# Graph network on one core: other pairing, buffers and queue order for the sums of transposed x

## The diff under test

Node tiles are now paired by two lists, (2,3), (4,5), (0,8), (1,9), (6,7), in the place of (t, t + 5). Two of five pairs then have neighbouring rows, and their sums are made from the two transposed tiles while both are on chip; for the other three the first tile is fetched again into a buffer of the pair's own, taken from the zone that the products' outputs use at other times. The jobs at which sums are made are others, and most come earlier; at p = 0 of a weight product they stand ahead of VectorE's other work in the step. The stores of the sums go out from ScalarE's queue. In the sync queue the loads of units stand before the loads of weight pairs and before the stores, and at an entry the first units and pairs may come some jobs earlier or later. The row sums of the attention have bank 1 for their own, and outputs of aggregations use four banks in turn, before six. In a step of a weight product ScalarE first makes the casts for coming jobs and then copies the product. The core of the diff:

```diff
+TOP, BOTTOM = (2, 4, 0, 1, 6), (3, 5, 8, 9, 7)
+SUMMED = (0, 1, 4, 2, 3)
...
-    UNIT_LOAD.setdefault(max(_j - 5, _late - 2), []).append(_u)
+    UNIT_LOAD.setdefault(LAST_GATE + (-2, -1, -1, 0, 2)[_u] if _u < NH else max(_j - 5, _late - 2), []).append(_u)
...
-        _gate = JOBS[_before].kind == "gate"
         for _k in range(4):
-            SLAB_AT.setdefault(_before - 2 + _gate, []).append(4 * _P + _k)
+            SLAB_AT.setdefault(_before - 2 + (JOBS[_before].kind == "gate" and _k > 1), []).append(4 * _P + _k)
         for _i in range(2):
-            PAIR_LOAD.setdefault(_before - 4 + _gate, []).append(2 * _P + _i)
+            PAIR_LOAD.setdefault(_before - 4, []).append(2 * _P + _i)
...
-    XPOS[0, _d] = J0[3] + _d + 3 if _d < 8 else LAST_GATE + 2 * _d - 14
+    XPOS[0, _d] = J0[3] + _d + 3 if _d < 7 else LAST_GATE + 2 * _d - 13
...
-S_JOB = [48, 49, 51, 53, 55,
-         AJ[0][6][0], AJ[0][7][0], AJ[0][8][0], SJ[2][0][1], SJ[2][1][0],
-         AJ[1][7][1], AJ[1][8][1], AJ[1][9][1], SJ[4][0][1], SJ[4][1][0],
-         AJ[2][7][1], AJ[2][8][1], AJ[2][9][1], SJ[5][0][1], SJ[5][1][1]]
+S_JOB = [J0[3] + 6, J0[3] + 8, LAST_GATE + 2, LAST_GATE + 4, LAST_GATE + 6,
+         AJ[0][4][0], AJ[0][6][0], AJ[0][8][0], AJ[0][9][0], SJ[2][0][2],
+         AJ[1][5][1], AJ[1][7][1], AJ[1][9][1], SJ[4][0][0], SJ[4][0][4],
+         AJ[2][5][1], AJ[2][7][1], AJ[2][9][1], SJ[5][0][0], SJ[5][1][0]]
 NS = len(S_JOB)
-X1_AT, S_STORE = {}, {}
-S_X = [(0, 1, 0, 1, 0)[n] if n < 5 else 2 * (n % 5 == 1) for n in range(NS)]
-S_O = [S_X[n] if n < 5 else 0 for n in range(NS)]
+X1_AT, S_AT, S_STORE = {}, {}, {}
 for _n, _j in enumerate(S_JOB):
     S_AT.setdefault(_j, []).append(_n)
-    S_STORE.setdefault(_j + 1, []).append(_n)
-    _same = [i for i in range(_n) if S_X[i] == S_X[_n] and i // 5 == _n // 5]
-    X1_AT.setdefault(max(before(_j, 9.0), S_JOB[_same[-1]] + 2 if _same else 0), []).append(_n)
+    S_STORE.setdefault(_j + (JOBS[_j].kind != "gate"), []).append(_n)
+    if _n % NH >= 3:
+        X1_AT.setdefault(before(_j, 14.0) if _n >= NH else J0[3] + 3 + _n % NH, []).append(_n)
...
-LOW_TILE = (2, 1, 0, 2, 1, 0, 2, 1, 2, 0)
+LOW_TILE = [_d % 3 for _d in range(NT)]
...
-    return (5, 0, 1, 2, 3, 4)[YI[j] % 20 % 6]
+    return (2, 3, 4, 0)[YI[j] % 20 % 4]
 
 
 LAST_BANKS = (bank_of(NJ - 1), 1)
+
+
+SUM_BANK = 1
...
-            add(first, j, Group("sum", 6 + job.d % 2, job.d))
+            add(first, j, Group("sum", SUM_BANK, job.d))
...
-                add(after, j, Group("att", 6 + d % 2, d))
+                add(after, j, Group("att", 5 if job.kind == "ag" else 6 + d % 2, d))
...
+                    row(4096, [f"XS{i}" for i in range(4)], [128, 2 * QW], f32),
...
+        def sums_at(n):
+
+            I, i = divmod(n, NH)
+            b = max(i - 2, 0)
+            if b == 0:
+                return I, SUMMED[i], b, mx["X10"], mx["SO0"]
+            return I, SUMMED[i], b, XS[b - 1 + 2 * (I > 0)], XS[b - 1 + 2 * (I == 0)]
+
+        def stored(q, which, n):
+
+            I, i = divmod(n, NH)
+            q.wait_ge(which[max(i - 2, 0)], 16 * (I + 1 if i > 2 else 3 * I + i + 1))
...
-                else:
+                if i == 2 and last.kind == "gate":
                     product(q, LAST_GATE - 1)
-                if i < 3 and JOBS[UJ[35 * w] - 1].kind == "ag":
-                    product(q, AJ[JOBS[UJ[35 * w] - 1].a][NT - 2][0])
+                elif i == 2 and last.kind == "ag":
+                    product(q, AJ[last.a][NT - 2][0])
...
-                I, t = divmod(n, NH)
-                if n == 0:
-                    q.wait_ge(d_ts, 16 * 4)
-                elif n == 1:
-                    q.wait_ge(s_tanh, e_done(LAST_GATE))
-                elif n == 15:
-                    q.wait_ge(d_ts, 16 * 24)
-                same = [i for i in range(n) if S_X[i] == S_X[n]]
-                if same:
-                    q.wait_ge(d_sx[S_X[n]], 16 * len(same))
-                if S_X[n] == 2:
-                    product(q, UJ[35 * (2 * I if I < 3 else 5) - 1])
-                row_stored(q, I, t)
-                sy.dma_start(X1[S_X[n]][:], xt_d[I][t]).then_inc(d_x1[S_X[n]], 16)
-
-            def store_s(n):
-                I, t = divmod(n, NH)
-                q.wait_ge(s_sum4, n + 1)
-                sy.dma_start(s_d[I][t][1], X1[S_X[n]][:]).then_inc(d_sx[S_X[n]], 16)
-                sy.dma_start(s_d[I][t][0], SO[S_O[n]][:]).then_inc(d_so[S_O[n]], 16)
+                I, t, b, wide, _o = sums_at(n)
+                if I == 1:
+                    q.wait_ge(s_tt, TE[X_GROUP[1, 5 + b]])
+                else:
+                    q.wait_ge(s_xo, NT * (I - 1) + 6 + b if I else 2 * b)
+                row_stored(q, I, TOP[t])
+                sy.dma_start(wide[:], xt_d[I][TOP[t]]).then_inc(d_x1[b], 16)
...
-                if j - 1 > LAST_GATE and j - 1 < NJ and JOBS[j - 1].w in SELF and JOBS[j - 1].kind == "sw":
-                    store_own(j - 1)
-                for n in S_STORE.get(j, []):
-                    store_s(n)
-                for m in SUM_STORE.get(j, []):
-                    store_sum(m)
+                for u in UNIT_LOAD.get(j, []):
+                    load_unit(u)
                 for i in PAIR_LOAD.get(j, []):
                     load_pair(i)
-                for u in UNIT_LOAD.get(j, []):
-                    load_unit(u)
                 if j + 2 < NJ and JOBS[j + 2].kind == "ag":
                     load_rows(j + 2)
                 for a, d in AR_LOAD.get(j, []):
                     load_tile(a, d)
                 for n in X1_AT.get(j, []):
                     load_x1(n)
+                if j - 1 > LAST_GATE and j - 1 < NJ and JOBS[j - 1].w in SELF and JOBS[j - 1].kind == "sw":
+                    store_own(j - 1)
+                for m in SUM_STORE.get(j, []):
+                    store_sum(m)
...
+            def store_s(n):
+                I, t, b, wide, other = sums_at(n)
+                q.wait_ge(s_sum4, n + 1)
+                ac.dma_start(s_d[I][t][1], wide[:]).then_inc(d_sx[b], 16)
+                ac.dma_start(s_d[I][t][0], other[:]).then_inc(d_so[b], 16)
...
-                    product(q, LAST_GATE if u == 2 else LAST_GATE - 2)
+                    product(q, LAST_GATE - 2 + u)
                 elif i < 3 and JOBS[UJ[35 * w] - 1].kind == "ag":
-                    a = JOBS[UJ[35 * w] - 1].a
-                    product(q, AJ[a][NT - 1 if i == 2 else NT - 3][0])
-                    if i == 1:
-                        q.wait_ge(d_sx[2], 16 * sum_uses(S_X, 2, NH * INPUT[w] + 1))
+                    product(q, AJ[JOBS[UJ[35 * w] - 1].a][NT - 3 + i][0])
...
+                for n in S_STORE.get(j, []):
+                    store_s(n)
             for j in range(LAST_GATE + 1, NJ):
...
                 if job.kind == "sw":
+                    ahead(j)
                     copied(j)
                 elif job.a == 2:
                     unit_elu(j)
@@ -1785,11 +1802,14 @@
                     turned(i)
                 for l, d in APPLY_AT.get(j, []):
                     apply(l, d)
-                ahead(j)
+                if job.kind == "ag":
+                    ahead(j)
                 if job.kind == "sw":
                     summed(j)
                 elif job.a == 0:
                     relu(j)
+                for n in S_STORE.get(j, []):
+                    store_s(n)
...
-                I, t = divmod(n, NH)
-                a, o, x5 = X1[S_X[n]], SO[S_O[n]], XT[(NT * I + NH + t) % 2][:].rearrange("p k n -> p (k n)")
-                q.wait_ge(s_te, TE[X_GROUP[I, NH + t]])
-                q.wait_ge(d_x1[S_X[n]], 16 * sum_uses(S_X, S_X[n], n))
-                before_ = [i for i in range(n) if S_O[i] == S_O[n]]
-                if before_:
-                    q.wait_ge(d_so[S_O[n]], 16 * len(before_))
-                elif n == 0:
-                    q.wait_ge(d_ts, 16 * 4)
-                if n == 15:
-                    q.wait_ge(d_ts, 16 * 24)
+                I, t, b, w, o = sums_at(n)
+                a, x5 = (XT[(NT * I + rows_[t]) % 2][:].rearrange("p k n -> p (k n)") for rows_ in (TOP, BOTTOM))
+                q.wait_ge(s_te, TE[X_GROUP[I, BOTTOM[t]]])
+                if b:
+                    a = w
+                    q.wait_ge(d_x1[b], 16 * (I + 1))
+                    if I == 0:
+                        q.wait_ge(s_xo, 4 + 2 * b)
+                elif n % NH:
+                    stored_sums(q, n - 1)
+                elif I:
+                    stored_sums(q, n - 3)
+                if n in (0, 15):
+                    q.wait_ge(d_ts, 16 * (24 if n else 4))
                 chain("v", ve.tensor_tensor(o[:, QW:2 * QW], x5[:, 0:QW], x5[:, QW:2 * QW], ALU.add))
                 chain("v", ve.tensor_tensor(o[:, 0:QW], a[:, 0:QW], x5[:, 0:QW], ALU.subtract))
                 mine()
-                chain("v", ve.tensor_tensor(a[:, 0:QW], o[:, QW:2 * QW], a[:, 0:QW], ALU.subtract))
-                mine()
```

(93 more changed lines are left out.)

8 lines of the change are left out of this document (4 added, 4 removed).

## The computation

```python
def block0(x):   # x1 = x @ W1 + b1, then four gated sums over edges
    x1 = x @ W1 + b1
    g = x1
    for k in range(4):
        alpha = tanh(g[col] @ gw[k][:512] + g[row] @ gw[k][512:] + gb[k])
        g = g + segment_sum((dis[row] * dis[col])[:, None] * alpha * g[row], col)
    return concatenate([x1, g], axis=1)
def sage(h, Ws, Wn, b):
    mean = segment_sum(h[src], dst) * deg_inv[:, None]
    return h @ Ws + mean @ Wn + b
def block1(x):   # two layers, each with two weight products
    return sage(relu(sage(x, Ws0, Wn0, b0)), Ws1, Wn1, b1)
def block2(x):   # attention
    h = x @ W2
    e = exp(-leaky_relu((h @ a_l)[src] + (h @ a_r)[dst], 0.1))
    return elu(segment_sum(e[:, None] * h[dst], src) / (segment_sum(e, src)[:, None] + 1e-5))
def block3(x):   # normalised sum
    return relu(segment_sum((x @ W3)[src] * norm[:, None], dst) + b3)
for f in (block0, block1, block2, block3):
    x = layernorm(x + f(x))
```

## The kernel as it stood

| | |
|---|---|
| median of 3 runs | 1536.05 us (1534.73 to 1536.58) |
| time of the profiled execution | 1536.79 us |
| its span | 1535.0 us |
| granted TensorE clock, mean | 0.985 |
| TensorE busy | 1461.9 us, 95% |
| VectorE busy | 1065.9 us, 69% |
| ScalarE busy | 801.6 us, 52% |
| GpSimd busy | 235.4 us, 15% |
| chain that ended last | PE 60%, DVE 13%, DMA 11%, ACT 9% |
| moved | 322.59 MB, mean 210 GB/s |

### Profiler output for the unedited kernel

How to read it: one execution, slowest core, us unless ns; L and a number is a source line. 1 busy time by engine, 2 the same in 40 slices (tenths; PEclk the granted TensorE clock), 3 DMA queues, 4 the chain that set the end, 5 groups by cost and what they waited for, 6 DMA issues and landing times.

```text
span 1535.0 us, 19642 instructions
## 1 busy us (share of the span) xinstructions
PE 1461.9 (95%) x6625; PEld 1164.4 (76%) x6625; DVE 1065.9 (69%) x1765; ACT 801.6 (52%) x1568; POOL 235.4 (15%) x329
## 2 busy tenths in 40 slices
PE   7999999999879999999999999999999999989997
PEld 6887877778667777888777778776777777767776
DVE  9888889987555676556556766778568666656555
ACT  7677776768535355433453553344565665455321
POOL 0110021334210000000100001652002443100011
PEclk9999999999989999999999999999999999999999
DMA  5334175336788978456889784688554753764353
GB/s 202 121 119 133 42 255 179 123 100 223 263 311 321 341 280 297 162 188 250 279 325 331 276 297 136 224 293 326 180 150 140 235 168 133 269 224 154 111 149 94
DMA packets 145490, 322.59 MB, mean 210 GB/s; under 512 B 26666, under 2 KB 53796, under 8 KB 142312
## 3 DMA queue, kind: packets, MB, share of 16 engines
q1 hardware_dynamic: 133854, 282.45, 54.4%
q10 hardware_dynamic: 11530, 38.77, 7.1%
HBM read 212.07 MB, written 109.10 MB: 209 GB/s over the span
## 4 chain that ended last, share of the span: by engine, by line
PE 60%; DVE 13%; DMA 11%; ACT 9%; issue 4%; SPq 2%; POOL 1%; ACTq 0%; DVEq 0%; POOLq 0%
PE bank L1287 11%; PE bank L1298 8%; PE bank L1270 7%; PE bank L1271 7%; PE bank L1272 7%; DMA us<-xt_d 4%; ACT Tt L1420 4%; PE bank L1291 3%; PE bank L1289 3%; DMA us<-s_d 3%; PE bank L1242 2%; PE bank L1239 2%; PE bank L1240 2%; DVE Tt L1834 2%; PE bank L1167 1%
## 5 line engine op out<-in xcount | busy, mean ns | idle before, releaser
L2126 DVE TENSOR_TENSOR ul<-us,uh 128x500 fp32r<-128x500 f32 x210 | 142.3, 679 | 182.3 <-ACT uh L1562 182.2
L1287 PE MATMUL bank<-Zh,Mh 125*125 125x512 f32 (+1 forms) x610 | 241.0, 396 | 0.0
L1562 ACT CAST uh<-us 128x500 fp32r<-128x500 f32 x210 | 127.7, 610 | 193.8 <-DMA us<-xt_d 88.2
L1270 PE MATMUL bank<-s0h,uh 128*125 128x512 f32 x440 | 177.2, 403 | 14.9 <-DVE ul L2126 7.8
L1270 PE MATMUL bank<-s1h,uh 128*125 128x512 f32 x400 | 162.4, 406 | 20.7 <-DVE R L1923 12.4
L1271 PE MATMUL bank<-s0l,uh 128*125 128x512 f32 x440 | 175.6, 399 | 0.0
L1272 PE MATMUL bank<-s0h,ul 128*125 128x512 f32 x440 | 175.0, 398 | 0.0
L1271 PE MATMUL bank<-s1l,uh 128*125 128x512 f32 x400 | 160.4, 401 | 0.0
L1272 PE MATMUL bank<-s1h,ul 128*125 128x512 f32 x400 | 159.9, 400 | 0.0
L1298 PE MATMUL bank<-Zl,Mh 125*125 125x512 f32 (+1 forms) x410 | 158.8, 389 | 0.0
L1287 PEld LDWEIGHTS bank<-Zh,Mh 125*125 125x125 f32 x610 | 114.2, 187 | 27.3
(11 more groups left out here) (220 smaller groups left out, 3189.1 us busy)
## 6 DMA issues: line engine op xcount, KB each, us to landing
us<-s_d SPq DMA_DIRECT2D x120, 250.0 KB, 5.1
t_d<-TB SPq DMA_DIRECT2D x24, 1024.0 KB, 4.9
WSA<-t_d SPq DMA_DIRECT2D x48, 512.0 KB, 5.5
us<-xt_d SPq DMA_DIRECT2D x90, 250.0 KB, 5.2
Ar<-a_d SPq DMA_DIRECT2D x70, 312.5 KB, 3.1
xt_d<-XT ACTq DMA_DIRECT2D x40, 500.0 KB, 4.3
x_d<-XO ACTq DMA_DIRECT2D x30, 512.0 KB, 3.8
R<-x_d SPq DMA_DIRECT2D x60, 256.0 KB, 4.3
```

The source lines that it names most:

```text
L1270: te.matmul(o, a, SH[h][k][:], start=(new and k == 0), stop=False, skip_group_check=not new)
L1287: te.matmul(o, hi_[:, s, :], zh, start=(s == 0), stop=False)
L1562: ac.copy(uh[U_RING[u]][:], us[U_RING[u]][:]).then_inc(s_uh, 1)
L2126: ve.tensor_tensor(ul[U_RING[u]][:], us[U_RING[u]][:], uh[U_RING[u]][:].bitcast(f32), ALU.subtract).then_inc(s_ul, 1)
```

## Measured

The kernel now needs 3.1% less time.

The kernel after takes 1488.60 us (median of 4, 1484.04 to 1488.68), the kernel before 1535.39 us (1533.73 to 1536.58): a ratio of 0.9689, interval 0.9668 to 0.9710, 47 us faster. The profiled execution of the kernel after took 1484.04 us and was the fastest of the four; its granted clock was 0.995, that of the others 0.990 to 0.993.

The account below looks back on a forecast made before the run. TensorE, busy 95% of the span, was taken to set the time. Entries 11 us, waits inside products 3 and clock 2 made 16 us won: 1520 us, between 1506 and 1534 us.

Parts of the forecast that it names:

- the banks, charged nothing: Aggregation outputs: four banks instead of six still leave three products of distance, so no time was charged.
- four stretches around the entries: 20 us each, where weight products follow aggregations or gates: 17.5 us idle in all, lower clock worth at most another 8 us.
- The entries, sized by one of them: Starts of weight products after aggregations or gates: about 2.8 us won at each of four, 11 us.
- The waits inside the products: TensorE waiting for VectorE's combination of two products, held up by sums and lower parts: 3 us won from 17.1.
- The clock, 2 us forecast: TensorE's granted clock, 0.79, 0.87 and 0.92 in three of four stretches at entries: 2 us won.
- The prediction's way to be slower: Stores in ScalarE's stream and node sums ahead of the combination delay casts 2 us at each of several entries: 1545 us.

## Looking back

### Why the prediction was wrong

The direction was right (faster, given 0.87), the size was not: 16 us forecast, 47 measured, and 1488.6 us lies under the range of 1506 to 1534 us. The main cause of the outcome is the wait ahead of the attention's row sums, 17 to 18 us, which the sum had at nothing; next come the node sums at the first weight product, with 12 of the 19 us that the other pairing and its timing gave, and the sync queue's order, 10 us. These were measured in different kernels and are no strict sum. Row sums, queue order and casts first together gave 26 us in the kernel before, everything else 19 us, which makes 45 of the 47.

**The step that failed most: the banks, charged nothing.** The prediction looked at four stretches around the entries to weight products and said of the banks only that four for outputs leave enough distance. In the aggregation of the attention, which no row showed, TensorE stood 10.4 us idle and lost 5.1 us to the clock. Each node tile's row sum is a small matmul that stood right behind the transposes of x and used their banks, so TensorE waited until ScalarE had copied the transposed tile, and the next product waited behind it. With only the row sums (and four banks for outputs) changed, the kernel before became 18 us faster (ratio 0.988); with the four banks alone it stayed (1.0005); with the change complete but the row sums put back, it was 17 us slower than the full change. Moving the row sum one product later in TensorE's queue, banks untouched, gave the same 18 us (0.9882). So the cost needs both, a bank that another engine has still to empty and a place right behind the matmuls that filled it. The Trainium skill ("TensorE: Matmul & The Clock Gate", section "Step-by-step: what each phase is for") says that matmuls stay in program order and only weight loads are pulled ahead; the trace agrees, with eight waits of 9.6 us in all for the copy, and products that start only behind the row sum.

**The entries, sized by one of them.** The prediction took the 2.8 us between the end of a sum and the start of a fetch, times four, for 11 us. The mechanism was there, but the first weight product is another case: it took 124.1 us before and 106.4 after, 17.7 us less. There all five sums fell inside the stage, together with the last transposes (in the kernel after two of them are made ahead of it, and these need no fetch); one sum waited for a fetch that waited for the sum before it, and ScalarE waited 9.4 us for them before it could copy a tile and cast a unit. Without any sums that stage took 108.0 us and the whole kernel 42 us less. The other pairing with its buffers and the earlier sums, with row sums, stores, queue order and casts put back, gave 19 us, 12.1 in that stage; whether the pairs, the buffers or the earlier times give it was not tested apart. At the fifth weight product, where the figure of 2.8 us was read, the gain was 3.3 us, and at the sixth 2.7 us, near the forecast; a second profile of the kernel after, with 0.7 and 0.4 us, says that these two are not well known.

**The waits inside the products, 3 us forecast of 17.1.** TensorE's waits for VectorE's combination of two products fell by 12.8 us, to 4.3. The reason given, sums that stand ahead of the combination, fits: with the queue order alone these waits stayed at 17.1 us, without sums they were 2.0. The sync queue's order, which had no term of its own, gave 10 us alone (ratio 0.9934), 8.5 of them in the first weight product, where casts waited 20.5 us for fetches in place of 48.8. Pair loads and stores of sums that waited for VectorE had stood ahead of the unit loads. With the old order put back in the complete change, but for its first steps and the stores of sums, the kernel took 1490.90 us, not told apart from 1488.60. That does not make the order worthless there: row sums, stores, order and copy undone together cost 29 us, undone singly about 15 in sum, so some of them stand in for each other.

**The clock, 2 us forecast.** The mean granted clock rose from 0.985 to 0.995, worth 15.6 of the 52.8 us between the two profiles; by a second profile of the kernel after, at 0.992, it is about 11. In the two stretches at the first entry the clock was 0.79 and 0.87 before, a mean of stretches at 2.4 and at 1.2 GHz; in the attention's aggregation matmuls that follow each other every 0.23 us at the upper level did so every 0.43 us at the lower. The prediction saw 8 us of it in its four stretches and took a quarter; in the first weight product the clock's cost fell from 8.5 to 1.7 us with the idle time, and in the attention's aggregation from 5.1 to 0.

Three parts of the change did nothing or worse. Casts ahead of the copy gave 0.9989 (0.9973 to 1.0006) alone, and the complete change with the copy first was faster, 1485.64 against 1491.24 us on one chip. Stores of sums from ScalarE's queue made no difference as long as they stand behind the unit loads (1488.66 us with them back in the sync queue). The Trainium skill ("Trainium Kernel Development and Optimization", section "Key Constraints") says that several issuing queues share the same DMA engines and save only the time of issuing; that run agrees. The earlier jobs of the first units, slabs and pairs gave nothing either (1489.12 us without them). The prediction's way to be slower, stores and sums that hold up casts, did not come true: with node sums behind the lower parts again the kernel took 1488.08 us, also no difference.

### What to carry to other kernels

Look at every stretch in which the bounding engine is idle, not only at those where the diff's largest part acts: here a bank of its own for one small matmul was worth more than a third of the gain, in a stage that had 10.4 us idle. A small operation in an in-order queue costs what its slowest input costs, and everything behind it pays; here moving it one long operation later was as good as a bank of its own. When short idle times end, count the clock that comes back with them. Parts undone one by one can each look harmless and still cost together: here about 15 us in sum, and 29 at once.

### What the runs showed of the hardware

In the attention's aggregation of the kernel before, TensorE, otherwise full, stood idle four times for 0.97 us and four times for about 1.45 us. After three of the four longer times the granted clock fell to half for a while, 5.1 us of clock in all, and after none of the shorter ones; both idle time and loss went with the wait. Idle time alone does not tell: the same kernel also stood idle for 2.6 us at 757.6 us with no fall behind it. In the first weight product without sums 3.1 us idle came with 4.7 us of clock, but 3.2 us of idle time stand just ahead of that stage. Medians of the same kernel differed from one set of runs to another by up to 0.2% (the kernel after 1488.60 and 1491.24 us), so parts worth under 5 us were told apart only side by side on one chip.
